# Lower tiles of three columns multiplied by themselves, row sums on VectorE, and identity products in early gaps

**Trace summary.** How to read it: one execution, slowest core, us unless ns; L and a number is a source line. 1 busy time by engine, 2 the same in 40 slices (tenths; PEclk the granted TensorE clock), 3 DMA queues, 4 the chain that set the end, 5 groups by cost and what they waited for, 6 DMA issues and landing times.

```text
span 396.5 us, 7593 instructions; the slowest of 8 cores (392.4 to 396.5 us)
## 1 busy us (share of the span) xinstructions
PE 366.0 (92%) x2802; PEld 353.2 (89%) x2802; DVE 182.0 (46%) x336; ACT 105.9 (27%) x226; POOL 89.9 (23%) x98
## 2 busy tenths in 40 slices
PE   0848599999999999999999999999999999999995
PEld 0848499989999999999999999999999989988773
DVE  1111867309944722754114123122233688788644
ACT  3342541413300040000000300002032466587810
POOL 1011013112030040050300330010037484547420
PEclk9997565599999999999999999999999999999999
DMA  7899999949899999989978979899824053410001
GB/s 207 286 343 338 336 334 340 314 149 313 261 319 346 340 338 336 350 291 305 306 250 279 338 238 288 275 329 301 288 64 150 2 166 84 176 33 24 0 2 53
DMA packets 15300, 94.08 MB, mean 237 GB/s; under 512 B 1824, under 2 KB 2848, under 8 KB 5024
## 3 DMA queue, kind: packets, MB, share of 16 engines
q1 hardware_dynamic: 15264, 93.59, 71.5%
HBM read 93.06 MB, written 0.52 MB: 236 GB/s over the span
## 4 chain that ended last, share of the span: by engine, by line
PE 80%; DMA 11%; DVE 3%; ACT 3%; issue 2%; SPq 0%; DVEq 0%; ACTq 0%
PE ps L665 60%; DMA xs<-x 5%; DMA tiles<-adj 4%; PE ps L698 4%; PE ps L766 3%; PE ps L782 3%; PE ps L784 3%; PE ps L783 3%; DMA more_tiles<-adj 2%; PE ps L724 2%; PE ps L656 1%; PE ps L753 1%; DVE low L546 1%; ACT hY L578 1%; ACT turned L591 1%
## 5 line engine op out<-in xcount | busy, mean ns | idle before, releaser
L665 PE MATMUL ps<-U,tiles 128*128 128x130 f32 (+1 forms) x1696 | 194.2, 275 | 0.8 <-DMA tiles<-adj 0.8
L665 PEld LDWEIGHTS ps<-U,tiles 128*128 128x128 f32 x1696 | 191.9, 191 | 1.1 <-issue 0.9
L507 DVE TENSOR_TENSOR acc<-acc,ps 128x258 f32<-128x258 f32 x56 | 23.1, 422 | 71.0 <-PE ps L665 70.6
L384 POOL TENSOR_TENSOR power<-degree,half_neg 128x4 f32<-128x4 f32 x8 | 8.1, 1010 | 178.9 <-DVE degree L474 178.9
L600 ACT ACTIVATE acc<-ps 128x520 f32<-128x520 f32 x8 | 4.8, 599 | 149.4 <-DVE degree L474 149.4
L665 PE MATMUL ps<-U,more_tiles 128*128 128x129 f32 (+1 forms) x352 | 40.8, 274 | 0.0
L665 PEld LDWEIGHTS ps<-U,more_tiles 128*128 128x128 f32 x352 | 40.1, 191 | 0.1
L698 PE MATMUL ps<-W1s,turned 128*128 128x128 f32 x128 | 22.5, 349 | 9.9 <-ACT turned L591 9.9
L698 PEld LDWEIGHTS ps<-W1s,turned 128*128 128x128 f32 x128 | 21.2, 259 | 10.9 <-issue 10.9
L782 PE MATMUL ps<-hi,Yparts 128*128 128x512 f32 x64 | 25.6, 399 | 1.0 <-DVE low L546 1.0
L783 PE MATMUL ps<-hi,Yparts 128*128 128x512 f32 x64 | 24.9, 390 | 0.0
(11 more groups left out here) (69 smaller groups left out, 371.6 us busy)
## 6 DMA issues: line engine op xcount, KB each, us to landing
tiles<-adj SPq DMA_DIRECT2D x69, 1024.0 KB, 9.9
more_tiles<-adj SPq DMA_DIRECT2D x11, 1024.0 KB, 12.4
xs<-x SPq DMA_DIRECT2D x16, 512.0 KB, 9.3
out<-hY SPq DMA_DIRECT2D x4, 128.0 KB, 1.7
Wl1s<-Wl SPq DMA_DIRECT2D x1, 256.0 KB, 6.7
W1s<-W1t SPq DMA_DIRECT2D x1, 128.0 KB, 8.8
W2s<-W2t SPq DMA_DIRECT2D x1, 128.0 KB, 5.7
b2s<-b SPq DMA_DIRECT2D x1, 128.0 KB, 6.7
```

The costliest lines, as they stand in the source:

```text
L507: nc.vector.tensor_tensor(acc[:, at, 0:COL_ONE], acc[:, at, 0:COL_ONE], ps[:, 4 + half, 0:2 * UW].rearrange("p (b n) -> p b n", b=2)[:, :, ...
L665: last = nc.tensor.matmul(ps[:, bank, b * UW + cols.start:b * UW + cols.stop], tile[:, j, at:at + P], operand(j), start=opens and b == 0 a ...
```

**Old kernel.**

- time, median of 3: 398.92 us
- profiled execution, time: 398.46 us
- its span on the slowest core (8 cores: 392.4 to 396.5): 396.5 us
- busy: TensorE, VectorE, ScalarE, GpSimd: 366.0, 182.0, 105.9, 89.9 us
- TensorE instructions: 2802
- DMA: 94.08 MB, mean 237 GB/s
- matmuls of the helper at L665 in the chain that ended last: 60% of the span

**Task.**

```python
h = relu(layernorm(x))
h = (h @ W1.T + b1) @ W2.T + b2              # hidden size 128
A = adj + eye; r = A.sum(axis=1) ** -0.5
x = x + (r[:, None] * A * r[None, :]) @ h    # layer 0
h = relu(layernorm(x))
d = adj.sum(axis=1) ** -0.5                  # 0 where the sum is 0
x = x + relu(((d[:, None] * adj * d[None, :]) @ h) @ W + b)   # layer 1
```

**Change tried.**

- Six `ones` steps on TensorE are gone; the row sums of the tiles on and above the diagonal all come from VectorE (`sum`), now also those six.
- Tiles below the diagonal in columns 0 to 2 are multiplied by `erow`, each into the pair of banks that `col` uses, and brought to `acc` by a copy on ScalarE (`ecopy`, column 0) or an add on VectorE (`eadd`, columns 1 and 2). The row sum then takes its share of them from `acc`. The other tiles below the diagonal keep `row`, and `radd` on VectorE adds the row's bank to `acc`, in place of `acc` on ScalarE.
- `warm n` does n products of the identity with itself into an unused part of a bank: 43 at the start, 57 between the steps of the preparation.
- Loads, and the steps of all engines, are in a new order; 77 loads of tiles in place of 80.

The diff, with the order strings cut to their first lines:

```diff
@@ orders of TensorE @@
-ones 0 4, turn 0, hidden 0, turn 1, ones 1 5, hidden 1, ones 0 2, turn 2, hidden 2, turn 3, ones 0 1, deg 0
-hidden 3, ones 1 3, turn 4, ones 1 2, hidden 4, row 1 0, col 0 0, deg 1, turn 5, hidden 5, row 2 0, turn 6
-col 0 1, hidden 6, row 3 0, turn 7, row 2 1, hidden 7, deg 2, row 3 1, col 2 2, row 4 0, col 0 2, col 1 2
-row 3 2, row 4 2, deg 3, row 4 1, col 2 3, row 5 1, row 4 3, col 1 3, row 5 2, col 0 3, row 5 3, deg 4
...
+warm 43, turn 0, hidden 0, warm 6, turn 1, warm 1, hidden 1, warm 10, turn 2, hidden 2, warm 23, turn 3
+hidden 3, turn 4, warm 1, hidden 4, deg 0, warm 6, turn 5, warm 1, hidden 5, warm 9, col 0 0, erow 1 0, turn 6
+erow 3 0, erow 7 0, erow 4 0, erow 6 0, hidden 6, deg 1, erow 2 0, col 0 1, col 1 1, turn 7, erow 5 0
+erow 2 1, hidden 7, erow 3 1, deg 2, erow 6 1, erow 5 1, erow 3 2, col 0 2, col 1 2, col 2 2, erow 5 2
+erow 7 1, erow 4 1, deg 3, erow 6 2, erow 4 2, col 0 3, col 3 3, col 2 3, row 4 3, col 1 3, deg 4, row 5 3
+col 1 4, col 3 4, col 0 4, row 5 4, col 2 4, deg 5, row 6 3, row 6 4, col 0 5, col 3 5, row 6 5, col 1 5
...
@@ orders of VectorE @@
-mean 0, mean 1, mean 2, sum 0 0, mean 3, sum 0 5, sum 0 3, sum 0 6, sum 0 7, mean 4, fold 0, mean 5, degA 0
-d0 0, sum 1 1, d1 0, scaleU 0, sum 1 4, sum 1 6, sum 1 7, fold 1, degA 1, d0 1, mean 6, sum 2 5, add 0 0
-scaleU 1, mean 7, sum 2 3, sum 2 7, sum 2 6, sum 2 2, sum 2 4, fold 2, add 0 1, d1 1, degA 2, d0 2, scaleU 2
...
+sum 0 7, mean 0, mean 1, mean 2, sum 0 4, sum 0 1, sum 0 5, sum 0 0, mean 3, sum 0 3, mean 4, sum 0 2, mean 5
+sum 0 6, fold 0, degA 0, d0 0, sum 1 1, mean 6, scaleU 0, add 0 0, d1 0, sum 1 5, sum 1 6, sum 1 3, sum 1 4
+sum 1 2, sum 1 7, fold 1, sum 2 2, degA 1, d0 1, scaleU 1, mean 7, add 0 1, sum 2 6, add 1 1, sum 2 7, sum 2 3
+sum 2 4, eadd 2 1, sum 2 5, fold 2, d1 1, eadd 3 1, degA 2, eadd 6 1, d0 2, scaleU 2, eadd 5 1, d1 2, sum 3 3
+eadd 3 2, add 0 2, sum 3 4, add 1 2, sum 3 7, add 2 2, sum 3 5, eadd 5 2, sum 3 6, eadd 7 1, fold 3, eadd 4 1
...
@@ orders of ScalarE @@
-relu0 0, turned0 0, relu0 1, sq 0, ucopy 0, relu0 2, sq 1, turned0 1, ucopy 1, relu0 3, turned0 2, sq 2
-ucopy 2, sq 3, turned0 3, relu0 4, ucopy 3, turned0 4, relu0 5, sq 4, acc 0, ucopy 4, turned0 5, relu0 6
-ucopy 5, acc 1, turned0 6, ucopy 6, relu0 7, turned0 7, acc 2, acc 3, sq 5, sq 6, acc 4, acc 5, acc 6, sq 7
...
+relu0 0, turned0 0, sq 0, relu0 1, ucopy 0, turned0 1, sq 1, ucopy 1, relu0 2, turned0 2, sq 2, relu0 3
+ucopy 2, turned0 3, relu0 4, ucopy 3, turned0 4, sq 3, ucopy 4, relu0 5, turned0 5, ucopy 5, relu0 6, sq 4
+ecopy 1 0, ecopy 3 0, turned0 6, ecopy 7 0, ecopy 4 0, ecopy 6 0, ecopy 2 0, relu0 7, sq 5, ucopy 6, turned0 7
+ecopy 5 0, ucopy 7, sq 6, ohi 0 0, ohi 0 1, ohi 2 0, sq 7, ohi 2 1, b2a 0, turned 0, b2a 2, turned 2, turned 3
...
@@ order of loads @@
-x 0, t 0 4 17, x 1, weights, t 0 5 16, t 0 3 15, t 1 5 14, x 2, t 0 6 13, t 0 2 12, t 0 0 11, t 0 1 10, x 3
-t 0 7 9, t 1 1 8, x 4, t 1 3 7, t 1 6 6, x 5, t 1 4 5, t 1 2 4, t 1 0 3, t 2 3 2, t 1 7 1, x 6, t 2 0 0
-t 2 5 8, t 2 6 6, t 3 0 3, x 7, t 2 7 11, t 2 2 1, t 2 1 0, t 2 4 10, t 3 1 11, t 3 2 3, t 3 5 6, t 4 0 0
...
+x 0, weights, t 0 7 17, x 1, t 0 4 16, t 0 3 15, x 2, t 0 6 14, t 0 1 13, x 3, t 0 5 12, t 0 0 11, t 0 2 10
+x 4, t 3 0 9, t 1 6 8, x 5, t 7 0 7, t 1 3 6, t 1 1 5, t 6 0 4, x 6, t 1 0 3, t 1 5 2, t 1 4 1, t 4 0 0
+t 1 2 17, t 1 7 11, x 7, t 2 2 3, t 2 0 9, t 2 6 7, t 2 3 0, t 5 0 11, t 2 7 4, t 2 1 9, t 2 4 13, t 3 1 5
+t 2 5 4, t 6 1 11, t 5 1 9, t 3 2 13, t 3 3 4, t 5 2 5, t 3 4 11, t 3 7 9, t 3 5 13, t 7 1 10, t 3 6 17
...
                 if kind == "loop":
-                    pool.wait_ge(acc_ok, g + 1)
                     pool.wait_ge(U_ok, g + 1)
-                    nc.gpsimd.tensor_tensor(acc[:, blocks(g)], acc[:, blocks(g)], U[:, blocks(g)], ALU.add
-                                            ).then_inc(loop_ok, 1)
+                    if in_psum[g] or by_itself[g]:
+                        wait_row_read(pool, g)
+                        last = nc.gpsimd.tensor_tensor(acc[:, blocks(g)], acc[:, blocks(g)], U[:, blocks(g)], ALU.add)
+                    else:
+                        last = nc.gpsimd.tensor_copy(acc[:, blocks(g)], U[:, blocks(g)])
+                    last.then_inc(loop_ok, 1)
                 if kind == "olo":
...
-                    rowsum = row_psum[g % 2][:, :, :, COL_ONE]
+                    total = row_psum[g % 2][:, :, :, COL_ONE]
+                    if by_itself[g]:
+                        wait_by_itself(dve, g, 1)
+                        nc.vector.tensor_tensor(rowsum.rearrange("p (k b) -> p k b", k=2), total,
+                                                acc[:, blocks(g), COL_ONE].rearrange("p (k b) -> p k b", k=2), ALU.add
+                                                ).then_inc(rowsum_ok, 1)
+                        dve.wait_ge(rowsum_ok, sum(1 for r in range(g + 1) if by_itself[r]))
+                        total = rowsum.rearrange("p (k b) -> p k b", k=2)
                     for layer, diagonal in ((0, 1.0), (1, 0.0)):
-                        last = nc.vector.tensor_scalar(degree[:, layer].rearrange("p (k b) -> p k b", k=2), rowsum,
+                        last = nc.vector.tensor_scalar(degree[:, layer].rearrange("p (k b) -> p k b", k=2), total,
                                                        diagonal, TINY, ALU.add, ALU.max)
                     last.then_inc(degA_ok, 1)
+                if kind == "eadd":
+                    r, c = step[1:]
+                    before = by_itself[r][[q[2] for q in by_itself[r]].index(c) - 1]
+                    for half in range(2):
+                        dve.wait_ge(unit_ps, unit_of["erow", r, c] + half + 1)
+                        dve.wait_ge(ecopy_ok if before[0] == "ecopy" else eadd_ok, 2 * nth[before] + half - 1)
+                        at = slice(QB * r + 2 * half, QB * r + 2 * half + 2)
+                        nc.vector.tensor_tensor(acc[:, at], acc[:, at],
+                                                ps[:, 4 + half, 0:2 * UW].rearrange("p (b n) -> p b n", b=2), ALU.add
+                                                ).then_inc(eadd_ok, 1)
+                if kind == "radd":
+                    dve.wait_ge(degA_ok, g + 1)
+                    for half in range(2):
+                        wait_by_itself(dve, g, half)
+                        at = slice(QB * g + 2 * half, QB * g + 2 * half + 2)
+                        nc.vector.tensor_tensor(acc[:, at, 0:COL_ONE], acc[:, at, 0:COL_ONE],
+                                                row_psum[g % 2][:, half, :, 0:COL_ONE], ALU.add).then_inc(radd_ok, 1)
                 if kind == "d0":
...
+                if kind == "ecopy":
+                    r, c = step[1:]
+                    for half in range(2):
+                        act.wait_ge(unit_ps, unit_of["erow", r, c] + half + 1)
+                        at = slice(QB * r + 2 * half, QB * r + 2 * half + 2)
+                        nc.scalar.activation(acc[:, at], ps[:, 4 + half, 0:2 * UW].rearrange("p (b n) -> p b n", b=2),
+                                             ACT.Copy).then_inc(ecopy_ok, 1)
                 if kind == "ohi":
...
                     if kind == "row":
                         pe.wait_ge(U_ok, c + 1)
                     if opens and r >= 2:
-                        pe.wait_ge(acc_ok, r - 1)
-                    cols = slice(COL_D0 if kind == "ones" and not opens else 0, UW)
+                        wait_row_read(pe, r - 2)
+                    cols = slice(0, UW)
                     operand = (lambda j: pick_one[:, cols]) if kind == "ones" else (lambda j: U[:, QB * c + j])
                     for half in range(2):
                         multiply(tile, half, 2 * (r % 2) + half, operand, cols, opens, closes=False)
+                if kind == "warm":
+                    for n in range(g):
+                        nc.tensor.matmul(ps[:, WARM_BANK, 2 * UW:2 * UW + P], ident[:, :], ident[:, :], start=step == pe_steps[0],
+                                         stop=True, skip_group_check=True)
+                if kind == "erow":
+                    r, c = step[1:]
+                    wait_loaded(pe, first_stay(r, c))
+                    pe.wait_ge(U_ok, c + 1)
+                    for half in range(2):
+                        wait_bank(step, half)
+                        multiply(slot(first_stay(r, c)[0]), half, 4 + half, lambda j: U[:, QB * c + j], slice(0, UW), True,
+                                 closes=True)
                 if kind == "deg":
                     pe.wait_ge(fold_ok, g + 1)
+                    if not in_psum[g] and g >= 2:
+                        wait_row_read(pe, g - 2)
                     for b in range(QB):
                         at = (b % 2) * UW
                         last = nc.tensor.matmul(ps[:, 2 * (g % 2) + b // 2, at + COL_D0:at + UW],
                                                 folded[:, b * P:(b + 1) * P], pick_one[:, COL_D0:UW],
```

(100 more changed lines are left out.)

3 lines of the change are left out of this document (removed).

**Effect.** The kernel now needs 3.2% less time.

The changed kernel takes 386.85 us, the median of 4 runs (385.7 to 388.6), against 399.6 us for the kernel before beside it: a ratio of 0.968, 95% interval 0.963 to 0.973. That is 12.8 us less. The profiled execution spans 385.6 us on its slowest core, where the one of the kernel before spans 396.5.

The account below looks back on a forecast made before the run. The prediction took TensorE to bound the kernel after 60 us, with loads setting the new start. A 15 us lead, less a us or two, gave 398.9 - 14 = 385 us, range 375 to 394 us.

Parts of the forecast that it names:

- The first product with U starts near 64 us, set by the load of x group 6 and 18.5 MB ahead of it: Early stage: scaleU 0 stands behind mean 6, so U is ready near 64 us, 15 us earlier than 79.34.
- The third degree step waits for row 2's last tile; the sum closes near 117 us, with 12 products done against 7.6: Before the third degree step: last tile, about 36 MB down the queue, arrives near 113 us; lead about four tiles, 15 us.
- The 100 identity products cost the path almost nothing: Early stage on TensorE: the identity products lie in waits for x and should cost the path almost nothing.
- The lead of 15 us stays, less a us or two for early products at the low clock and for waits: After the third degree step: TensorE is bound by its own products, the lead stays; 398.9 - 14 = 385 us.
- the two slow row sums: Between 60 and 76 us on TensorE: two 2-column row-sum products at a granted clock near 0.5, 6.83 us each, removed.
- The strongest way to the other side: VectorE delays scales of columns 1 to 3 beyond the lead, reloads collide with the end: 404 us; slower had chance 0.04.

**Why the prediction came out right, and where a step was off.**

**The main cause of the 12.8 us.** (Ratios below are to the kernel before on the same chip; the changed kernel's is 0.968. Starts of products are those of the slowest core.) TensorE, which bounds the rest of the kernel, is about four tiles ahead when the early stage ends: the 13th tile product with U starts at 118.9 us, and before the change near 134.1 us (over the eight cores 116.9 to 119.0 against about 129 to 134). From the third degree step the changed kernel loses part of that again, but no waits of size follow: TensorE is busy for 59.9 of 60 us from 140 to 200 us, and for 98.2 of 100 us from 200 to 300 us. Three parts make the lead, and the runs hold the first two apart, the third only as one piece:

- The row sums stood in front of the first product with U, and ran at half the clock for the most part. In the kernel before, three 2-column row sums take 5.43, 6.83 and 6.83 us between 50 and 76 us. Made 130 columns wide, and nothing else changed, the last two take 3.74 us each, the first product starts at 67.3 us in place of 79.3, and the kernel takes 391.7 us (ratio 0.977): 2.3% of the time, out of the 3.2% that the whole change gains, with all row sums still on TensorE. (In the profiled executions the span falls by 6.5 us of 10.9.)
- Taking them off TensorE alone starts the products sooner still (64.9 us) but gives only 397.4 us (ratio 0.991). VectorE then has all of row 1 to sum, TensorE runs dry after two tiles and waits 4.4 us for the second degree step, and the low clock before and after that wait takes another 4.6 us. Of a lead of 14.5 us at the first tile, 5.4 are left at the third.
- The tiles below the diagonal multiplied by themselves, with the orders and loads built round them, fill that wait: six tiles are done at the second degree step, in place of two. Only with the row sums moved as well does the time come to 386.85 us. With the lower tiles in place but all six row sums back on TensorE, 130 columns wide, it is 393.1 us (0.977), no better than the wide sums in the old order. With only the three sums of row 0 put back, where TensorE has gaps ahead of the first product with U, nothing is lost (387.9 us, 0.964): the cost lies in the three of row 1. In the orders that were run, neither half brought anything beyond what wide sums give without the other. Whether the moved sums would do better alone with the clock held up wasn't run.

**"The first product with U starts near 64 us, set by the load of x group 6 and 18.5 MB ahead of it": right.** The load landed at 61.5 us and the product started at 63.8 us. The load counts here because the scale of U stands behind the mean of that group: with the scale put ahead of it, U was used at 57.8 us.

**"The third degree step waits for row 2's last tile; the sum closes near 117 us, with 12 products done against 7.6": right, and the likely reason that an earlier start is worth nothing more.** The step ran at 117.5 us with 12 tiles done; the kernel before had done 6 + (117.5 - 111.6) / 3.6 = 7.6 at that time. The loads ran at 320 to 346 GB/s in every slice from 10 to 125 us. With the scale of U and two tiles moved ahead of other steps, so that U was used 6 us sooner, the step came no sooner and the time was the same within the noise (ratio 0.969 against 0.968). The Trainium skill, in "DMA: Bandwidth & Descriptors", Specifications, gives about 358 GB/s as the limit of the memory for one core, half of what a stack has for its two cores. The slices of the changed kernel agree: the highest is 347. In the kernel before, ten microseconds of another core read 366, so it is no sharp bound. The rate is not the whole of it, and the run with the earlier start doesn't isolate the start: its order of products freed a tile slot later, the loads fell to 241 GB/s for ten microseconds, the load ahead of the step was issued 1.7 us later, and the step ran at 121.2 us, 3.7 us later than in the changed kernel.

**"The 100 identity products cost the path almost nothing": right, and they bring nothing either.** Without them the kernel took 387.3 us (ratio 0.966 against 0.968, a difference within the noise). They do hold the clock: it was 1.00 from 30 to 50 us with them and 0.75 and 0.57 without. But TensorE had slack there, and the products with U come at the high clock in both.

**"The lead of 15 us stays, less a us or two for early products at the low clock and for waits": the term was too small.** The sum took off 1 us. Of 15.2 us, 2.8 went in the two tiles after the third degree step (10.1 us in place of 7.3, at a granted clock of 0.72 from 118.9 to 128.9 us, after waits that left TensorE busy for 16.6 of 20 us), and 1.8 us in one wait for an add on VectorE after 200 us. That leaves 10.6, near the 10.9 us by which the spans of the two profiled executions differ; the medians differ by 12.8, as the profiled execution of the kernel before was its fastest. The forecast of 385 us missed by 1.9 us, though this term was too small by 3.6: part of the near hit is luck. Those slow tiles were not the early ones that I had in mind, but the ones behind a wait.

**What the forecast didn't see.** It saw the two slow row sums, and booked them as work to be removed. That the low clock went with their 2-column form, and that widening one slice would bring most of the gain, it left out. It also counted 12 tiles ahead of 117 us, which was right, but never asked which part of the change makes them possible: without the lower tiles the move of the sums is worth 0.9% of the 3.2%.

**The strongest way to the other side**, in the prediction, was VectorE holding back the scales of columns 1 to 3. VectorE's busy time did rise from 182 to 205.6 us, but row 2's sum waited for its tile (2.66 us on VectorE at 113.8 us), and closed 3.6 us after it landed. VectorE isn't free of blame: one load of that chain was issued only when VectorE had summed the tile in its slot (104.2 us).

What stays open: the changed kernel loads 77 tiles in place of 80 (90.95 MB against 94.08), and its later orders differ too. No run changed those alone, so how they share in the third part isn't known. The lower tiles with narrow row sums on TensorE weren't run either.

**What to carry to other kernels.**

Look at the granted clock of a busy stretch before taking work out of it: here a stretch that was 100% busy ran at half clock, and giving its products more columns, and nothing else, was worth 2.3% of the time out of the 3.2% of the whole change. When work is moved off the engine that binds, ask what that engine may do in the meantime; moving the row sums brought 0.9% alone and over 3% together with tiles that could be multiplied early. And where a later step hangs on a load at full rate, don't expect an earlier start ahead of it to help: here 6 us bought nothing, and the order that gave them freed a slot later.

**What the runs showed of the hardware.**

- On the slowest core of the kernel before, TensorE was 100% busy from 57 to 76 us, mostly with 2-column products, and was granted 1.2 GHz (0.50). On six other cores a group of these products ran at the high clock (3.7 to 4.1 us), and then, with no wait between, the next took 6.8 us: the clock fell under a busy engine. With 130 columns in the same products the first group still took 4.5 to 5.3 us, and the next two ran at 2.4 GHz on every core, 3.7 to 3.8 us a group. The Trainium skill, in "TensorE: Matmul & The Clock Gate", section "What's actually happening", says the clock is throttled by default and that activity releases it. The wide form agrees with that. A full busy row by itself was no sign of it here, since the narrow form was just as busy and its clock stayed low or fell.
- Products with 2 and with 130 columns and a weight load each cost nearly the same at the high clock: 16 narrow ones took 3.63 us on core 0 of the kernel before (30.9 us, granted 1.00), 16 wide ones 3.74 us. The narrow form had almost nothing to gain.
- In the changed kernel, waits on the slowest core summed to 3.4 us between 100 and 120 us, the last of them 2.4 us; the granted clock of the next ten microseconds was 0.72, and two tiles took 2.8 us more: the slow stretch cost more than the last wait itself. On six of the eight cores that wait was 2.2 to 2.8 us and the two tiles took 8.8 to 10.1 us; on the other two it was 1.2 and 1.6 us, the clock stayed at 1.00 and the tiles took 7.4 us.
- A load waits for its slot as well as for the queue: with two tiles put elsewhere in TensorE's order, the loads of the changed kernel fell from 339 to 241 GB/s between 80 and 90 us.
